# Fifteen of sixteen state sums per row as accumulating DMAs, in a decoder layer on one core

## The diff under test

The sums 0 to 14 of a row leave VectorE: GpSimd issues each as a DMA from the product's buffer into `y` that adds to what is there, one after the other. The state's input, scan and product are now all in one buffer, `dbu` for even and `state` for odd states, so that the input of state n waits until the sum of state n-2 has landed. The last sum stays on VectorE. GpSimd's program puts sums, `wq` loads and three routing sends after each of the sums 5 to 14 into one order.

```diff
+        place = [dbu, state]
...
+            def summed(r, n):
+                return (r * (DS - 1) + n + 1) * 16
...
+                if n >= 2:
+                    dve.wait_ge(S["sum_ok"], summed(r, n - 2))
-                dve.tensor_tensor(dbu[:], du[:], b_bc[:, i:i + 1, :].to_broadcast([P, ET, T]), ALU.mult).then_inc(S["dbu_ok"], 1)
+                dve.tensor_tensor(place[i][:], du[:], b_bc[:, i:i + 1, :].to_broadcast([P, ET, T]), ALU.mult).then_inc(S["dbu_ok"], 1)
...
-                dve.tensor_tensor_scan(state[:].rearrange("p e t -> p (e t)"), dA, dbu[:].rearrange("p e t -> p (e t)"), 0.0,
-                                       ALU.mult, ALU.add).then_inc(S["scan_ok"], 1)
+                dve.tensor_tensor_scan(now, dA, now, 0.0, ALU.mult, ALU.add).then_inc(S["scan_ok"], 1)
...
-            def state_sum(r, n, dst=y):
-                dve.wait_ge(S["bc_free"], r * DS + n + 2)
-                dve.tensor_tensor(dst[:], y[:], dbu[:], ALU.add).then_inc(S["y_ok"], 1)
...
+            def last_sum(r):
+                dve.wait_ge(S["bc_free"], r * DS + DS + 1)
+                dve.wait_ge(S["sum_ok"], summed(r, DS - 2))
+                dve.tensor_tensor(y_end[:], y[:], place[(DS - 1) % 2][:], ALU.add).then_inc(S["y_ok"], 1)
...
+            def add_state(b, n):
+                pool.wait_ge(S["bc_free"], b * DS + n + 2)
+                if n == 0:
+                    pool.wait_ge(S["skip_ok"], b * ET + ET)
+                else:
+                    pool.wait_ge(S["sum_ok"], (b * (DS - 1) + n) * 16)
+                pool.dma_start(y[:], place[n % 2][:], accum_op=ALU.add).then_inc(S["sum_ok"], 16)
...
-            for b in range(NB - 1):
-                for group in range(G):
-                    load_wq(b + 1, group)
-                wait_apart(pool, S["slot_ok"], b + 1)
-                pool.wait_ge(S["lists_in"], 16)
-                for t in range(TT):
-                    for k in range(TOPK):
-                        send(t, k, S["sent"])
+            load_wq(0, 1)
+            for b in range(NB):
+                add_state(b, 0)
+                add_state(b, 1)
+                load_wq(b, 2)
+                for n in range(2, 4):
+                    add_state(b, n)
+                load_wq(b, 3)
+                add_state(b, 4)
+                for n in range(5, DS - 1):
+                    add_state(b, n)
+                    if b > 0:
+                        send_some(b - 1, (n - 5) * 3, 3)
+                    if n == 7 and b < NB - 1:
+                        load_wq(b + 1, 0)
+                if b > 0:
+                    send_some(b - 1, (DS - 6) * 3, TT * TOPK)
+                if b < NB - 1:
+                    load_wq(b + 1, 1)
```

More of the change, by code:

```diff
@@ L275, in decoder_layer @@
             exp_ok dA_ok oT_ok oc_ok sz_ok fT_ok rexp_ok
-            dve_step bn_ok ag_ok nw ln_x wqlo_ok wkvlo_ok xlo_ok klo_ok qlo_ok conv_ok kn_ok q_ok scan_ok bc_free o_ok on_ok x1_ok zr_ok ys_ok x2_ok xf_ok dbu_ok den_ok y_ok chain
+            dve_step bn_ok ag_ok nw ln_x wqlo_ok wkvlo_ok xlo_ok klo_ok qlo_ok conv_ok kn_ok q_ok scan_ok skip_ok sum_ok bc_free o_ok on_ok x1_ok zr_ok ys_ok x2_ok xf_ok dbu_ok den_ok y_ok chain
             lgs_ok act_ok slot_ok
@@ L1486, in skip @@
                 for e in range(ET):
-                    dve.tensor_scalar(y[:, e, :], state[:, e, :], d_skip[:, e:e + 1], None, ALU.mult)
+                    dve.tensor_scalar(y[:, e, :], state[:, e, :], d_skip[:, e:e + 1], None, ALU.mult).then_inc(S["skip_ok"], 1)
                 dve.memset(dA3[:, :, 0:1], 0.0).then_inc(S["dve_step"], 1)
                 dve.wait_ge(S["dve_step"], r + 2)
+            def summed(r, n):
+                return (r * (DS - 1) + n + 1) * 16
             def state_input(r, n):
@@ L1494, in state_input @@
                 dve.wait_ge(S[f"bc_in{i}"], r * (DS // 2) * 32 + (n // 2 * 32 + 32))
-                dve.tensor_tensor(dbu[:], du[:], b_bc[:, i:i + 1, :].to_broadcast([P, ET, T]), ALU.mult).then_inc(S["dbu_ok"], 1)
+                if n == 1:
+                    dve.wait_ge(S["skip_ok"], r * ET + ET)
+                if n >= 2:
+                    dve.wait_ge(S["sum_ok"], summed(r, n - 2))
+                dve.tensor_tensor(place[i][:], du[:], b_bc[:, i:i + 1, :].to_broadcast([P, ET, T]), ALU.mult).then_inc(S["dbu_ok"], 1)
             def state_scan(r, n):
+                now = place[n % 2][:].rearrange("p e t -> p (e t)")
                 dve.wait_ge(S["dA_ok"], r * DS * ET + n * ET + ET)
                 dve.wait_ge(S["dbu_ok"], r * DS + n + 1)
-                dve.tensor_tensor_scan(state[:].rearrange("p e t -> p (e t)"), dA, dbu[:].rearrange("p e t -> p (e t)"), 0.0,
-                                       ALU.mult, ALU.add).then_inc(S["scan_ok"], 1)
+                dve.tensor_tensor_scan(now, dA, now, 0.0, ALU.mult, ALU.add).then_inc(S["scan_ok"], 1)
             def state_product(r, n):
@@ L1506, in state_product @@
                 dve.wait_ge(S["scan_ok"], r * DS + n + 1)
-                dve.tensor_tensor(dbu[:], state[:], c_bc[:, i:i + 1, :].to_broadcast([P, ET, T]), ALU.mult).then_inc(S["bc_free"], 1)
-            def state_sum(r, n, dst=y):
-                dve.wait_ge(S["bc_free"], r * DS + n + 2)
-                dve.tensor_tensor(dst[:], y[:], dbu[:], ALU.add).then_inc(S["y_ok"], 1)
-                dve.wait_ge(S["y_ok"], r * DS + n + 1)
+                dve.tensor_tensor(place[i][:], place[i][:], c_bc[:, i:i + 1, :].to_broadcast([P, ET, T]), ALU.mult).then_inc(S["bc_free"], 1)
+            def last_sum(r):
+                dve.wait_ge(S["bc_free"], r * DS + DS + 1)
+                dve.wait_ge(S["sum_ok"], summed(r, DS - 2))
+                dve.tensor_tensor(y_end[:], y[:], place[(DS - 1) % 2][:], ALU.add).then_inc(S["y_ok"], 1)
+                dve.wait_ge(S["y_ok"], r + 1)
             def denominators(r, h):
@@ L1531, in later_heads @@
                             state_product(r, n)
-                            state_sum(r, n)
                         if group == 2 and j == 3:
@@ L1544, in last_states @@
                         dve.wait_ge(S["wout_used"], b * (H - 1) + 8)
-                    state_sum(b, n, y_end if n == DS - 1 else y)
+                        last_sum(b)
                     if n < DS - 1:
@@ L1605, in gated @@
             def gated(b):
-                dve.wait_ge(S["y_ok"], b * DS + DS)
+                dve.wait_ge(S["y_ok"], b + 1)
                 for t in range(TT):
@@ L1706, in start_heads @@
                 denominators(row, 1)
-                state_sum(row, 0)
                 q_norm(at.job("g1a"))
@@ L1714, in start_heads @@
                     gated(b)
-                state_sum(row, 1)
                 q_norm(at.job("g1b"))
@@ L1735, in start_heads @@
                 q_norm(at.job("g2a"))
-                state_sum(row, 2)
                 state_input(row, 3)
@@ L1743, in start_heads @@
                 q_norm(at.job("g2b"))
-                state_sum(row, 3)
                 if tail:
@@ L1754, in start_heads @@
                 state_product(row, 4)
-                state_sum(row, 4)
                 state_input(row, 5)
@@ L1925, in _, with send_some @@
                     pool.dma_start(out[NTOK + row:NTOK + row + rows, :], a["x"][row:row + rows, :]).then_inc(S[f"added{parity}"], 16)
-            wq_stored(pool)
-            for group in range(1, G):
-                load_wq(0, group)
-            for b in range(NB - 1):
-                for group in range(G):
-                    load_wq(b + 1, group)
-                wait_apart(pool, S["slot_ok"], b + 1)
-                pool.wait_ge(S["lists_in"], 16)
-                for t in range(TT):
-                    for k in range(TOPK):
-                        send(t, k, S["sent"])
+            def add_state(b, n):
[5 more added lines that the diff above has]
+                pool.dma_start(y[:], place[n % 2][:], accum_op=ALU.add).then_inc(S["sum_ok"], 16)
+            def send_some(b, first, count):
+                if first == 0:
+                    pool.wait_ge(S["slot_ok"], b + 1)
+                    pool.wait_ge(S["lists_in"], 16)
+                for i in range(first, min(first + count, TT * TOPK)):
+                    send(i // TOPK, i % TOPK, S["sent"])
+            wq_stored(pool)
+            load_wq(0, 1)
[17 more added lines that the diff above has]
+                    load_wq(b + 1, 1)
             def send_last(ks):
```

## The program it belongs to

```python
def step(state, xs):                      # 16 states n for each of 512 channels e
    d_t, B_t, C_t, u_t = xs
    dA = jnp.exp(d_t[..., None] * A)
    state = state * dA + (d_t * u_t)[..., None] * B_t[:, None, :]
    y_t = jnp.einsum('ben,bn->be', state, C_t)
    return (state, y_t)
...
y = y + D[None, :, None] * u
y = y * jax.nn.silu(z)
```

## The kernel as it stood

| what | before |
|---|---|
| time, median of three runs | 1762.98 us |
| the profiled execution, its span | 1759.8 us |
| TensorE, VectorE, ScalarE, GpSimd busy | 82%, 71%, 53%, 28% |
| 520 to 560 us: TensorE, VectorE, ScalarE busy | 36.54, 39.52, 31.66 us of 40 |
| 520 to 560 us: DMA share, GB/s | 0.20, 49 |
| 500 to 600 us: TensorE, VectorE busy, granted clock | 76.44, 98.62 us of 100, 0.93 |
| `wq` load of 1,024 KB, issue to landing, median | 8.6 us |
| B and C rows, 256 KB each, issue to landing, median | 3.7 and 4.6 us |

### Its profile

How to read it: one execution, slowest core, us unless ns; L and a number is a source line. 1 busy time by engine, 2 the same in 40 slices (tenths; PEclk the granted TensorE clock), 3 DMA queues, 4 the chain that set the end, 5 groups by cost and what they waited for, 6 DMA issues and landing times. The chain is left out here.

```text
span 1759.8 us, 25049 instructions
## 1 busy us (share of the span) xinstructions
PE 1436.2 (82%) x6762; PEld 1018.9 (58%) x6763; DVE 1245.9 (71%) x1543; ACT 941.3 (53%) x2428; POOL 499.0 (28%) x307
## 2 busy tenths in 40 slices
PE   4899888988988798898869879977863746899996
PEld 1577665446766453676755357765422535677774
DVE  5465898756699975767998468699885424667663
ACT  4666662457567335675743447766320424566662
POOL 0000000000028600000880000068301545666664
PEclk9799999989999998899989989999985878999998
DMA  6692132132332422142133124212601446999985
GB/s 236 254 262 85 40 116 85 48 97 61 97 85 65 125 73 70 45 144 72 40 98 120 50 72 124 93 38 51 206 22 52 113 110 146 224 234 241 236 204 69
DMA packets 128788, 202.45 MB, mean 115 GB/s; under 512 B 44984, under 2 KB 46473, under 8 KB 127552
## 3 DMA queue, kind: packets, MB, share of 16 engines
q1 hardware_dynamic: 75120, 86.70, 17.5%
q0 software_dynamic: 27840, 63.83, 14.9%
q10 hardware_dynamic: 25744, 50.87, 9.6%
HBM read 170.57 MB, written 46.21 MB: 123 GB/s over the span
## 5 line engine op out<-in xcount | busy, mean ns | idle before, releaser
L1918 POOL DMA_INDIRECT lists<-entry,slot x128 | 267.8, 2092 | 227.9 <-DVE slot L1686 190.2
L1501 DVE TENSOR_TENSOR_SCAN state<-decay,dbu 128x2048 f32<-128x2048 f32 x64 | 283.1, 4423 | 24.2 <-ACT decay L1051 22.9
L1914 POOL DMA_DIRECT2D wq<-wq_dram x30 | 21.5, 720 | 869.9 <-PE pair L581 744.2
L645 PE MATMUL bank<-v_aug,probs 128*128 128x129 f32 x2048 | 253.1, 283 | 8.1 <-ACT probs L1045 8.1
L645 PEld LDWEIGHTS bank<-v_aug,probs 128*128 128x128 f32 x2048 | 244.5, 198 | 17.2 <-ACT probs L1045 16.2
L755 PE MATMUL bank<-wout,o_t 128*128 128x512 f32 x512 | 236.1, 616 | 0.0
L1045 ACT ACTIVATE probs<-bank 128x512 f32<-128x512 f32 x256 | 145.8, 605 | 106.3 <-PE bank L627 93.3
L1051 ACT ACTIVATE decay<-delta,neg_a 128x511 f32<-128x511 f32 x256 | 164.8, 736 | 65.4 <-DVE state L1501 59.4
L755 PEld LDWEIGHTS bank<-wout,o_t 128*128 128x128 f32 x512 | 100.0, 199 | 122.5 <-issue 122.1
L1953 POOL DMA_INDIRECT out<-y_ring,add_ids x68 | 125.2, 1842 | 94.8 <-DMA out<-y_ring,add_ids 66.7
L1495 DVE TENSOR_TENSOR dbu<-du,b_bc 128x2048 f32<-128x2048 f32 x64 | 146.5, 2289 | 7.0 <-DMA c_bc<-bc_dram 5.2
(11 more groups left out here) (227 smaller groups left out, 2731.8 us busy)
## 6 DMA issues: line engine op xcount, KB each, us to landing
wq<-wq_dram POOLq DMA_DIRECT2D x30, 1024.0 KB, 8.6
w_raw<-in_w_exp ACTq DMA_DIRECT2D x32, 768.0 KB
wout<-in_wout SPq DMA_DIRECT2D x64, 256.0 KB, 2.8
b_bc<-bc_dram SPq DMA_DIRECT2D x64, 256.0 KB, 3.7
c_bc<-bc_dram SPq DMA_DIRECT2D x64, 256.0 KB, 4.6
w_raw<-in_w_exp ACTq DMA_DIRECT2D x32, 512.0 KB
lists<-in_const ACTq DMA_DIRECT2D x1, 8712.0 KB, 48.4
q_s<-in_x SPq DMA_DIRECT2D x4, 1024.0 KB, 8.1
```

Source lines behind the costliest of these rows:

```text
L645: mm = pe.matmul(bank_o[half][:, (t % 2) * (DH + 1):(t % 2 + 1) * (DH + 1)], probs[:, k, t * P:(t + 1) * P], v_aug[:, k, :], start=(k == 0 ...
L1501: dve.tensor_tensor_scan(state[:].rearrange("p e t -> p (e t)"), dA, dbu[:].rearrange("p e t -> p (e t)"), 0.0, ALU.mult, ALU.add).then_in ...
L1918: pool.indirect_dma_start(out=lists, out_offset=bass.IndirectOffsetOnAxis(ap=slot[:, t, k:k + 1].bitcast(U32), axis=0), in_=entry[:, t, :] ...
```

## Timing with the edit

New time over old: 0.9712, so faster.

The changed kernel takes 1711.0 us (median of four runs, 1710.76 to 1718.24) against 1762.85 us before: a ratio of 0.9712, 95% interval 0.9677 to 0.9747. The profiled execution took 1710.76 us with a span of 1709.0 us.

What follows compares the result with a forecast made beforehand. VectorE was taken to bound states 4 to 11 of each row, TensorE the rest. 1763 us less 36 for removed passes plus 8 for the query weights' hold-up gave 1735 us, between 1690 and 1800.

Steps and rivals of the forecast that it cites:

- VectorE paces these states, and a pass less shortens them: States 4 to 11 of each row: VectorE, about 11.6 us a state, sets the pace; the change removes one 2.29 us pass.
- At most 32 x 2.29 = 73 us, and TensorE's limit leaves half, 36 us: Dense stretches, 8 states in 4 rows: 73 us is the most to gain; with TensorE nearly full, about 36 us counted.
- 10.7 us a state: Dense stretch: TensorE's estimated busy time per state, from 36.54 of 40 us busy, against 9.3 us for VectorE alone.
- Outside the stretch little counts: Outside the dense stretches: TensorE is the limit, so little of the passes removed from VectorE there counts.
- A sum of 1,024 KB lands in 9 to 11 us: GpSimd's adding DMAs: each estimated to land in 9 to 11 us, just under the old period of a state.
- The query weights hold a sum up, 8 us in all: After sum 7: the next query weights share the queue and delay sum 8 by 2 us a row, about 8 us.
- The strongest way to a slower kernel, a landing after 14 us that paces every state: Adding DMAs cost two reads and a write, land after 14 us: 77 us more, 1840 us; chance of slower 0.30.

## Looking back

### Why the prediction was right in direction and too small in size

The forecast was 1735 us, 28 us less than before; measured were 1711.0 us. The main cause of the measured 51.9 us is the 2.29 us pass that VectorE no longer makes for each of states 4 to 11 of a row, where VectorE sets the pace. With the sums put back on VectorE, and the buffers and GpSimd's order kept, the kernel took 1764.75 us, as before; with only the sums of those eight states as DMAs it took 1719.39 us and kept 50.2 of the 53.5 us that the traces show as gained by the end of row 3.

- *VectorE paces these states, and a pass less shortens them:* right. Row 1 took 102.1 us from state 4 to 12 with VectorE busy 99.94, and 89.1 us with VectorE busy 81.08 afterwards.
- *At most 32 x 2.29 = 73 us, and TensorE's limit leaves half, 36 us:* this is the step that failed, in its size. From state 4 to state 12 the four rows lost 74.3 us of VectorE's work and became 46.1 us shorter, 1.44 us a state and 63% of the most possible. The 28.2 us between the two are new idle time of VectorE, and TensorE accounts for the smaller part of it: VectorE waited 8.0 us for TensorE, 5.7 us for ScalarE's decay factors, and 15.9 us for DMAs (landed sums, and one row of C). The "10.7 us a state" for TensorE came from 40 us in which it was busy 36.54, its fullest part; over the whole stretch of row 1 it was busy 78.54 us for eight states, 9.8 a state. TensorE's clock does not explain the difference: in row 1 the granted clock was 0.95 instead of 0.92, and the same work took 74.59 us, but in row 3 it was 0.92 instead of 0.95, and that row gained 10.7 us too; with only the sums of states 4 to 11 as DMAs row 1 kept 0.92 and took 90.7 us.
- *Outside the stretch little counts:* right, but little was not nothing. Some 7 us (53.5 less 46.1) were gained outside it, where the forecast put zero; with only the sums of states 4 to 11 as DMAs it was 1.2 us. VectorE's busy time fell by 6.8 and 9.0 us in the two other stretches of row 1, whose lengths changed by 0.8 and 0 us.
- *A sum of 1,024 KB lands in 9 to 11 us:* right; the medians are 9.6 and 9.3 us. But the forecast held this against the old period of a state, about 11.6 us. Without the pass a state costs VectorE 9.05 us at the least, so half of the sums (median 9.5 us) do not quite hide behind the next state: VectorE waited 14.8 us for landed sums in the whole kernel, and apart from the query weights the forecast had no term for that.
- *The query weights hold a sum up, 8 us in all:* only three of the four rows have such a load, so 2 us a row would be 6. The hold-up itself was there: the sum of state 8, issued behind the load, took 12.3, 11.5 and 12.2 us to land in rows 0 to 2, and 9.4 us in row 3, which has no load. But it does not add up. In row 1 VectorE's wait of 2.2 us ahead of state 10 ended with a row of C that had also taken 12.1 us. With this load issued after the sum of state 11 instead of 7, that wait shrank to 0.7 us and the one ahead of state 11 came to 1.7 us; from state 4 to state 12 the three rows gained 1.7 us together. The time, 1703.33 against 1708.71 us, leaves up to 5 us open.
- *The strongest way to a slower kernel, a landing after 14 us that paces every state:* the longest landing of a sum was 14.9 us, but half of them took no more than 9.5, so it did not come about.

With the sizes measured, the sum reads 1763 - 53.5 + 2.7 (the longer stage behind row 3) = 1712 us.

What remains after the change: VectorE is busy 81.08 of 89.1 us and still closest to the pace. Row 3 gave nothing at its end. There VectorE waits 4.4 us for decay factors and 3.5 and 4.9 us for rows of C, and the scans of states 13, 14 and 15 follow the one before after 14.58, 12.65 and 14.02 us (11.50, 16.72 and 11.51 before). So the lead over the kernel before fell from 53.2 us at state 12 to 51.7 at state 15.

### What to carry to other kernels

When one engine sets the pace of a stretch, a pass moved from it to a DMA pays in full only where the landing fits in the period that remains; here it just failed to, 9.5 us against 9.05, and 63% of the pass came through. Compare the landing with the new period, not the old one. To size the gain, take the next engine's limit over the whole stretch and not its fullest window, and count the waits for landings beside it. Taking a wait out of a tightly coupled loop is worth its length only if no other wait stands right behind it.

### What the runs showed of the hardware

- The adding DMAs kept the DMA engines busier than their bytes suggest. The GpSimd queue's share of the 16 engines rose from 14.9% of 1759.8 us to 33.2% of 1709.0 us, which over 60 sums is 5.1 us of all 16 engines for each. That is an upper bound, as the queue's other transfers took longer too: a load of the same size lands in 8.6 us in the kernel before and in 11.1 us beside the sums. For as many bytes the queue q1 of the kernel before took 3.7 us (86.70 MB in 17.5% of 1759.8 us). The landing of a sum ran from 7.2 to 14.9 us.
- The Trainium skill, page "DMA: Bandwidth & Descriptors", section "Anatomy of one DMA — SWDGE (gpsimd) path", fits a DMA with 2.0 us plus its bytes at 436 KB per us; for this size that gives an estimate of 4.4 us. None of the 60 sums came near it, with other transfers in flight: the shortest landing was 7.2 us, and the median of 9.5 us is more than twice as long.
- The stretch from the attention norm after row 3 to the end has the same instructions in all kernels measured here, yet it took 463.3 us in the kernel before, 466.0 and 465.5 in two executions of the changed kernel, 464.9 with the sums back on VectorE, 480.9 with eight sums as DMAs and 477.2 with the later load. A difference of 10 us between single executions can therefore lie in a stage that no edit touched; the starts of the scans are the safer measure of the states.
